# Moving the weight split of group 0 to staggered slots, a dummy activation, and other places for SyncE's loads

### What is the reference?

```python
def attn(x):                                   # x is already layer-normed
    q = l2norm(silu(causal_conv1d(x @ Wq, cq_w, cq_b))) / sqrt(d)
    k = l2norm(silu(causal_conv1d(x @ Wk, ck_w, ck_b)))
    v = silu(causal_conv1d(x @ Wv, cv_w, cv_b))
    gate, beta = x @ Wg, sigmoid(x @ Wb)
    def step(S, q_t, k_t, v_t, b_t):           # one token after another, 16 heads of 32
        err = (v_t - k_t @ S) * b_t
        S = S + outer(k_t, err)
        return S, q_t @ S
    o = rmsnorm(scan(step)) * nw * silu(gate)
    return o @ Wo
x = x + layernorm(attn(layernorm(x)))
x = x + layernorm(mx_quantize(layernorm(x)) @ mx_quantize(weight).T + bias)
```

### Which lines change?

In group 0 the split of the weights had one table of slots, `pieces_at`, for both engines; it has now three, for ScalarE's high halves (slots 8, 10, 12, 13), TensorE's rests (10, 12, 13, 15) and ScalarE's low halves (12, 13, 14, 16). ScalarE issues one activation of one column ahead of everything else. SyncE issues the load of the next x behind the residual's load of the same body and ahead of the store, one body earlier by its number, and a residual's load waits for an event of the middle of the body in addition: the gating of that group, or for the last two groups steps of the last recurrence.

```diff
--- before.py
+++ after.py
@@ -421,7 +421,9 @@
                   (q_term[1], 1.0), (state[0], 0.0), (hist_sum, 0.0), (w_stage["b"], 0.0)]
         init_pool_steps = len(filled) + 3 + 2 * H4
         w_pieces = [(name, kc) for name in split_order for kc in range(1 if name == "b" else Q4)]
-        pieces_at = {12: "k", 13: "qb", 19: "v", 23: "g"}
+        highs_at = {8: "k", 10: "qb", 12: "v", 13: "g"}
+        rests_at = {10: "k", 12: "qb", 13: "v", 15: "g"}
+        lows_at = {12: "k", 13: "qb", 14: "v", 16: "g"}
 
         def pieces_to(name):
 
@@ -463,8 +465,13 @@
 
                 if g == groups - 1:
                     sp.wait_ge(vtok_made.sem, vtok_made.after(g, 1))
+                    sp.wait_ge(o_full.sem, o_full.after(g, NC // 2))
                 else:
                     sp.wait_ge(out_made.sem, out_made.after(back(g, 2), NT))
+                    if g == groups - 2:
+                        sp.wait_ge(u_full.sem, u_full.after(groups - 1, 2))
+                    else:
+                        sp.wait_ge(gated.sem, gated.after(g, NT))
                 sp.wait_ge(res_loaded.sem, res_loaded.after(back(g, 1), 16))
                 sp.dma_start(x1_rows[g], x_g[g]).then_inc(res_loaded.sem, 16)
 
@@ -473,9 +480,8 @@
                     sp.wait_ge(out_made.sem, out_made.after(g, n + 1))
                     sp.dma_start(out_g[g][:, n], f_rows[g][:, n]).then_inc(stored.sem, 16)
 
+            load_next(0)
             for i in range(groups + len(ALL) - 1):
-                if i + 1 < groups:
-                    load_next(i)
                 if i == 1:
 
                     for n in range(NT):
@@ -485,6 +491,8 @@
                     load_residual(i - 2)
                 if i == groups:
                     load_residual(groups - 1)
+                if i + 2 < groups:
+                    load_next(i + 1)
                 if 0 <= i - 3 < groups:
                     store(i - 3)
             sp.wait_ge(stored.sem, stored.after(groups - 1, 16 * NT))
@@ -707,7 +715,7 @@
                         if "back" in stages:
                             step(g1, c)
                         if i == 0:
-                            for name in pieces_at.get(3 * c + n, ""):
+                            for name in rests_at.get(3 * c + n, ""):
                                 rest_of(name)
                         if i == 0 and (c, n) == TURN_MAX_AT:
                             turn_max()
@@ -918,6 +926,7 @@
                     if b >= D // C - 2:
                         made.then_inc(s.sem, 1)
 
+            act.activation(row_sum["f"][:, 0:1], ident[:, 0:1], ACT.Identity)
             norm_x(0)
             move_first_x()
             for name in "kqv":
@@ -943,14 +952,18 @@
                         square_of(g0, (5, 9).index(n))
                     if i == 0 and n in (1, 2):
                         sum_weight({1: "g", 2: "b"}[n])
-                    if i == 0:
-                        for name in pieces_at.get(n, ""):
+                    if i == 0 and n < 14:
+                        for name in highs_at.get(n, ""):
                             split_high(name)
+                        for name in lows_at.get(n, ""):
                             split_low(name)
                     if n == 14 and ahead:
                         norm_x(back(g0, -1))
                     if n in (15, 22):
                         gate_silu(g0, (15, 22).index(n))
+                    if i == 0 and n >= 14:
+                        for name in lows_at.get(n, ""):
+                            split_low(name)
                     if n == 18 and ahead:
                         move_x(back(g0, -1), 0)
                         move_x(back(g0, -1), 1)
```

### What did one profiled run look like?

The page is one execution under the profiler, slowest core; times in us unless marked ns, Lnnn a source line. Parts: engine busy times, 40 slices in busy tenths (PEclk is TensorE's granted clock), DMA queues, the critical chain, the costliest instruction groups (busy, mean ns, idle before and its releaser), DMA issues.

```text
span 640.8 us, 32810 instructions; the slowest of 8 cores (631.0 to 640.8 us)
## 1 busy us (share of the span) xinstructions
PE 555.3 (87%) x14450; PEld 398.6 (62%) x14450; DVE 511.4 (80%) x1247; ACT 322.1 (50%) x921; POOL 286.4 (45%) x411
## 2 busy tenths in 40 slices
PE   1996699769888988899889998999899989969995
PEld 0782368657675776568756876577657875645531
DVE  1399827999898989987998899897989889956552
ACT  2845545734574458443754277436743583324321
POOL 4016110445957145724465456526562655275241
PEclk9998899979989699999999999999999999959997
DMA  6700100020002000003000210002000100020001
GB/s 165 267 3 1 33 1 5 16 90 4 3 5 68 6 2 5 4 3 101 5 3 4 64 44 4 3 20 85 5 4 19 54 4 4 20 85 5 19 34 49
DMA packets 10323, 21.04 MB, mean 33 GB/s; under 512 B 963, under 2 KB 963, under 8 KB 10182
## 3 DMA queue, kind: packets, MB, share of 16 engines
q1 hardware_dynamic: 10182, 18.95, 9.0%
HBM read 14.75 MB, written 4.19 MB: 30 GB/s over the span
## 4 chain that ended last, share of the span: by engine, by line
PE 64%; issue 13%; DVE 12%; ACT 8%; POOL 2%; DMA 1%; SPq 0%; POOLq 0%; ACTq 0%; DVEq 0%
PE bank L649 7%; PE bank L536 7%; PE chain_ps L603 7%; PE bank L537 6%; PE bank L538 6%; PE bank L669 5%; PE o_ps L603 5%; DVE acc L1112 4%; PE bank L593 4%; PE bank L527 4%; PE state_ps L603 3%; PE chain_ps L613 2%; DVE outer L1199 2%; PE bank L516 2%; DVE inv L1203 1%
## 5 line engine op out<-in xcount | busy, mean ns | idle before, releaser
L1112 DVE SCALAR_TENSOR_TENSOR acc<-bank,taps,acc 128x253 f32<-128x253 f32 (+2 forms) x252 | 103.9, 468 | 0.0
L1203 DVE TENSOR_TENSOR inv<-inv,outer 128x30 f32<-128x30 f32 (+14 forms) x240 | 86.5, 361 | 8.0
L1199 DVE TENSOR_TENSOR outer<-inv 128x30 f32<-128x30 f32 (+14 forms) x240 | 87.3, 364 | 6.8
L839 ACT ACTIVATE u_sb<-chain_ps 128x128 f32<-128x128 f32 x64 | 17.9, 280 | 104.2 <-PE chain_ps L603 104.1
L649 PE MATMUL bank<-w_o,o_gated 128*128 128x512 f32 x128 | 65.7, 630 | 1.4 <-issue 1.4
L669 PE MATMUL bank<-w_f,late_rows 128*128 128x512 f32 x128 | 66.0, 642 | 0.0
L1540 POOL TENSOR_TENSOR neg_b_gram<-neg_b_gram,mask_rows 128x256 f32<-128x256 f32 x32 | 22.7, 729 | 74.8 <-DVE neg_b_gram L1160 74.8
L1554 POOL TENSOR_TENSOR o_rstd<-o_var,minus_half 128x16 f32<-128x16 f32 x16 | 46.5, 2919 | 20.2 <-DVE o_var L1225 20.2
L916 ACT ACTIVATE grid_q<-z_q,inv_scale 128x32 fp8e4<-128x32 f32 x224 | 48.8, 311 | 0.0
L1526 POOL TENSOR_TENSOR kv_tok<-v_tok,k_norm 128x1024 f32<-128x1024 f32 x8 | 15.3, 1913 | 74.2 <-issue 74.2
L593 PE MATMUL bank<-kq 32*32 32x64 f32 x2048 | 37.8, 217 | 10.9 <-issue 10.8
(11 more groups left out here) (247 smaller groups left out, 1548.5 us busy)
## 6 DMA issues: line engine op xcount, KB each, us to landing
x_in<-in_x_dram SPq DMA_DIRECT2D x8, 512.0 KB, 4.4
late_rows<-in_x_dram SPq DMA_DIRECT2D x7, 512.0 KB, 4.6
out_dram<-late_rows SPq DMA_DIRECT2D x12, 256.0 KB, 2.4
late_rows<-in_L_attn_Wk_dram SPq DMA_DIRECT2D x4, 256.0 KB, 6.8
late_rows<-in_L_attn_Wq_dram SPq DMA_DIRECT2D x4, 256.0 KB, 7.8
late_rows<-in_L_attn_Wv_dram SPq DMA_DIRECT2D x4, 256.0 KB, 8.7
late_rows<-in_L_attn_Wg_dram SPq DMA_DIRECT2D x4, 256.0 KB, 9.3
z_q<-in_L_ffn_weight_dram SPq DMA_DIRECT2D x2, 512.0 KB, 7.6
```

The costliest lines, as they stand in the source:

```text
L1112: dve.scalar_tensor_tensor(a[:, m, lag:], b[:, m, 0:G - lag], taps_of(g)[:, t, 2 * half + m, j:j + 1], a[:, m, lag:], ALU.mult, ALU.add).t ...
L1199: dve.tensor_tensor(o, inv[:, j + 1:, j:j + 1].broadcast_to([P, n, j]), inv[:, j:j + 1, 0:j].broadcast_to([P, n, j]), ALU.mult).then_inc(s ...
L1203: dve.tensor_tensor(inv[:, j + 1:, 0:j], inv[:, j + 1:, 0:j], o, ALU.add).then_inc(s.sem, 1)
```

### How long did it take before?

| | |
|---|---|
| median of 3 runs | 642.56 us (642.36 to 642.9) |
| the profiled execution | 643.09 us, span of its slowest core 640.8 us |
| spans of the 8 cores | 631.0 to 640.8 us |
| busy share of the span | TensorE 87%, VectorE 80%, ScalarE 50%, GpSimd 45% |
| chain that ended last, by engine | TensorE 64%, issue 13%, VectorE 12%, ScalarE 8%, GpSimd 2%, DMA 1% |
| mean granted TensorE clock, slowest core | 0.953 |

### Faster or slower?

New time over old: 0.9844, so faster.

| | before | changed |
|---|---|---|
| time, median | 642.46 us | 632.65 us |
| ratio, 95% interval | | 0.9844 (0.9815 to 0.9873) |
| the profiled execution | 643.09 us | 632.15 us |
| span of its slowest core | 640.8 us | 630.2 us |
| TensorE enters body 1 (core 6) | 93.49 us | 80.42 us |

The prediction was 632.3 us. The medians differ by 9.8 us, the profiled executions by 10.9 us.

A forecast was written before the change was run, and what follows sets the result against it. ScalarE and TensorE, taking turns over the weight split's 17 pieces, were taken to bound group 0's stage, with a VectorE and recurrence chain after it. 642.6 - 10 - 0.5 gave about 632; predicted 632.3 us, range 627.5 to 636.5.

The forecast's parts named there:

- The main cause: Group 0's weight split: staggering lets TensorE work on one weight while ScalarE makes the next high half, 1.99 us each.
- What bounds the stage: End of group 0's stage: ScalarE and TensorE, taking turns over 17 pieces, set it; VectorE idles 16.10 us.
- TensorE leaves the body near 83 us, with 1.3 us a piece: Group 0's split: walking the new slots from 48.7 us, TensorE leaves the body near 83 us instead of 93.5.
- VectorE waits about 4 us inside its inverse for the new x: First inverse: low halves of x come near 76.5 us, not 72.73; VectorE waits about 4 us, ending near 88.
- The next convolution starts near 90 us, about 10 us gained: Group 1's first convolution on VectorE can start near 90 us instead of 100.4, about 10 us gained.
- What follows shifts whole, as a chain bound by VectorE and the recurrence: After group 1's first convolution: a chain bound by VectorE and the recurrence should shift whole, keeping the 10 us.
- The loads cost nothing: SyncE's later x and residual loads land in about 4.6 us and should cost nothing.
- the feared 2 us in each of 7 groups: Rival: gated residual loads land about 2 us late for VectorE in 7 groups, giving 646 us; chance of slower 0.03.
- The dummy activation brings about 0.5 us: First norm: a 1.28 us table load leaves it, but waits for GpSimd and weights by DMA leave about 0.5 us.
- The sum: Whole kernel: 642.6 less 10 us from the stage and 0.5 us from the start, about 632 us.

### Why the prediction held, and which of its steps missed

**The main cause.** Taking turns was what cost the time: ScalarE made a high half, TensorE formed the rests, ScalarE moved them out, and each waited for the other, while VectorE stood idle for 16.10 us. Staggered, the same instructions take 29.9 us instead of 44.6, and VectorE's idle time is 1.95 us. With the split alone changed the kernel took 630.1 us (ratio 0.9792); with TensorE's part of the split in the same earlier slots, but each weight's high and low halves back to back on ScalarE, it took 645.2 us (1.0047); with the loads' places alone 643.95 us (1.001). So it is the overlap, neither the earlier slots nor the loads.

**What bounds the stage.** That ScalarE and TensorE set it and VectorE has room: right for the kernel before. In the changed kernel it is the other way round: TensorE is in the next body at 80.42 us, but the recurrence there waits for VectorE's inverse, made at 85.73 us, and the next convolution starts 1.95 us behind it. The prediction's own sum (inverse near 88, convolution near 90) went by that path.

**TensorE leaves the body near 83 us, with 1.3 us a piece.** Mis-sized: it was 80.42 us. A piece took 1.07 us from 58 us on. Over all 17, with a wait and a run of projections between them left out, it was 20.5 us, or 1.21 us a piece, which gives about 1.6 us of the 2.6; the first piece began at 48.28 us and not 48.7. Before, pairs of matmuls of a piece took up to 2.08 us after waits of 2.1 to 3.4 us, with a granted clock of 0.66 and 0.67 in these windows of 5 us; now such a stretch is left only between 54 and 58 us. From the distances of the pieces of `k`, `q` and `v`, the lower clock cost about 5 us before and 2 us now, an estimate against 1.07 us a piece. So about 3 of the 13 us that TensorE gained there came from the clock, as a consequence of the overlap. The Trainium skill, "TensorE: Matmul & The Clock Gate", section "What's actually happening", names just two rates, 1.2 and 2.4 GHz, with the lower one after idleness. The traces agree: windows of one microsecond show 0.50 or 1.00, with values between only where the rate changes, and the same matmul takes 0.42 or 0.27 us.

**VectorE waits about 4 us inside its inverse for the new x.** Right in kind, too large: it waited 2.48 us, since the split was done earlier than forecast and the low halves of x began at 74.46 us and not 76.5. The inverse ended at 85.7 us and not at 88.

**The next convolution starts near 90 us, about 10 us gained.** Mis-sized by the end of the inverse: 87.68 us, 12.8 us gained (12.2 us in the mean over the 8 cores).

**What follows shifts whole, as a chain bound by VectorE and the recurrence.** Nearly so in the mean: over the 8 cores the start of group 1 gained 12.2 us and the span 11.8 us. On core 6, the slowest, the start gained 12.8 us and the span 10.6 us; it stood 4.8 us above the mean span before and 6.1 us after. The bound was misread: the page of the kernel before puts 64% of the chain that ended last on TensorE and 12% on VectorE.

**The loads cost nothing.** This step probably missed. On one chip the kernel with the split and the dummy activation took 629.2 us (0.9774 to 0.981 of before) and with the loads moved too 631.35 us (0.9807 to 0.9855), but with the loads moved alone the ratio was 1.001 (0.9977 to 1.0043), so the cost is some 2 us by the medians and not clear of the noise. I had looked only at whether a load lands in time, and it does: no engine of the changed kernel waits for a residual's load, so the feared 2 us in each of 7 groups didn't come. What a load does to other engines wasn't in the sum: one stop of TensorE, for which the profile shows no cause, is 2.51 us behind such a load and 1.42 us without one. That these stops make up the 2 us is not shown: in the profiles of the two kernels on one chip the body in which they were read was equally long on cores 0 to 3.

**The dummy activation brings about 0.5 us.** Not contradicted, and not shown either: alone it took 639.7 us, 0.2 to 3.6 us less than before by the ratio, but the first convolution of group 1 started no earlier, and added to the split it left the ratio at 0.9792. The table load lasts 1.28 us and starts at 0.79 us now, but the second half of the norm waits 0.75 us for GpSimd instead. The Trainium skill, "ScalarE: Activation LUTs", section "What ACT_TABLE_LOAD costs", gives about 1283 ns for such a load, which the trace confirms.

**The sum.** Predicted were 10 us in the stage and 0.5 us at the start, and nothing given back. On the slowest core the stage gained 12.8 us, and 2.2 us of it are not in its span, which leaves 10.6 us. The two errors cancelled: that the total came so close to the forecast is luck, while the mechanism of the stage was foreseen.

### What carries over to other kernels?

When two engines hand a job to and fro and a third stands idle behind it, look at who works while the other waits; moving the job earlier as it is only moves the wait. Put the next producer's step between the previous one's production and its use, as far as the buffers between them reach (three banks here), and mind what stands behind it in program order. A load that lands in time can still cost something elsewhere, so a change of its place is worth its own measurement.

### What did the runs show of the hardware?

TensorE stopped for 0.9 to 1.7 us at one fixed place of its instruction stream in every kernel whose loads were elsewhere, with no semaphore that the profile shows, and for up to 2.51 us where a 512 KB load of x had been issued some 3 us before. The Trainium skill, "Runtime: NRT & Kernel Launch", section "Instruction fetch mechanics", says that a sequencer streams its instructions through a DMA queue of its own, in blocks, at a cost that is "mostly hidden". The profile does list queues of the kind `instruction`, and in this straight-line code the stop isn't hidden, if it is such a fetch; that it is one was not tested.

The lower clock also appeared after short waits: it was down for 3 to 4 us after a wait of 2.63 us at 54.30 us in the changed kernel, and a pair of matmuls then took 1.96 us where it took 1.02 at the full rate.
